# A two-layer MetaFormer block: later squares of weights, image pairs in the last expert phase, and sums with 32 moving columns

## The edit

It has three parts. The eight weight squares that stood ahead of ScalarE's copy of the attention's result stand behind it. In the second mixture, group 1 is processed by image pairs: all 16 experts for the first two images of the group, then all 16 for the other two. One chunk is then one expert with the 128 rows of a pair and all four hidden chunks (12 up matmuls of 128 columns in place of 6 of 256, 12 down matmuls as before), two experts share one bank, one YS buffer and one store, and the eight gathers of the first pair wait for its rows alone. Sums over partitions by TensorE move 32 columns of ones in place of one; ScalarE reads one of every 32 result columns.

```diff
-                        last = mm(V(g)[:, j:j + 1], tile(SQ, g, j), c("inv"), start=True, stop=True)
+                        last = mm(V(g)[:, j * WIDE:(j + 1) * WIDE], tile(SQ, g, j), c("ones")[:, 0:WIDE],
+                                  start=True, stop=True)
...
-                    mm(U(g)[:, j:j + 1], tile(Q2, g, j), c("ones")[:, 0:1], start=True, stop=True)
+                    mm(U(g)[:, j * WIDE:(j + 1) * WIDE], tile(Q2, g, j), c("ones")[:, 0:WIDE], start=True, stop=True)
                 for j in range(TL):
-                    last = mm(U(g)[:, TL + j:TL + j + 1], tile(SQ, g, j), c("ones")[:, 0:1], start=True, stop=True)
+                    last = mm(U(g)[:, (TL + j) * WIDE:(TL + j + 1) * WIDE], tile(SQ, g, j), c("ones")[:, 0:WIDE],
+                              start=True, stop=True)
...
-                        last = mm(V(g)[:, BANK + b:BANK + b + 1], tile(XC, g, t), c("ones")[:, 0:1],
-                                  start=j == 0, stop=j == TPI - 1)
+                        last = mm(V(g)[:, BANK + b * WIDE:BANK + (b + 1) * WIDE], tile(XC, g, t),
+                                  c("ones")[:, 0:WIDE], start=j == 0, stop=j == TPI - 1)
...
-            squares(SQUARES[("attention", 0)])
             for g in range(G):
                 act.wait_ge(attn_done, g + 1)
                 op(SQ[:, g, :], V(g), ACT.Identity, bias=s("bv")).then_inc(attn_ready, 1)
+            squares(SQUARES[("attention", 0)])
...
+            def up_pair(t):
+                q, e = divmod(t - CHUNKS // 2, E1)
+                pe.wait_ge(w_low, 2 * (L1.id + e + 1))
+                bank, at = 4 + t % 2, (E1 + e) * L1.SPU + q * P
+                for k in range(HC):
+                    for n, (wp, xp) in enumerate(PARTS):
+                        last = mm(psum[:, bank * BANK + k * P:bank * BANK + (k + 1) * P], weight(L1, e, wp, k * P),
+                                  XG[:, xp, at:at + P], start=n == 0, stop=n == 2)
+                return last
+
+            def down_pair(t):
+                e, at = t % E1, (6 + t // 2 % 2) * BANK + t % 2 * P
+                for ch in range(HC):
+                    for n, (hp, wp) in enumerate(PARTS):
+                        last = mm(psum[:, at:at + P],
+                                  HT[:, t // 2 % 2, hp, (t % 2 * HC + ch) * P:(t % 2 * HC + ch + 1) * P],
+                                  weight(L1, e, wp, HID + ch * P), start=t % 2 == 0 and ch == 0 and n == 0,
+                                  stop=ch == HC - 1 and n == 2, skip_group_check=True)
+                return last
...
+                elif u >= L1.E:
+                    first = L1.id + 2 * u % E1
+                    v_.tensor_tensor(YS[:, v, 0:2 * P].rearrange("p (t d) -> p t d", d=P),
+                                     psum[:, bank * BANK:bank * BANK + 2 * P].rearrange("p (t d) -> p t d", d=P),
+                                     y_scale[:, first:first + 2].unsqueeze(2).broadcast_to([P, 2, P]), ALU.mult
+                                     ).then_inc(ys_ready[1], 1)
...
-                    for v in range(2):
-                        pool.wait_ge(ys_stored[i][v], 16 * (g + 1) * L.E // 2)
                     for j in range(TL):
+                        if j == 0 or (i == 1 and g == 1 and j == TL // 2):
+                            units = (g + 1) * L.E - (L.E // 2 if i == 1 and g == 1 and j == 0 else 0)
+                            for v in range(2):
+                                pool.wait_ge(ys_stored[i][v], 16 * units // 2)
                         for k, buf in ((0, GA), (1, GB)):
-                            gather(buf[:, g], row[:, g, k, :], y_rows[i][g], j, gathered[g][j // 2])
+                            if i == 1 and g == 1:
+                                q = j // (TL // 2)
+                                gather(buf[:, g], row[:, g, k, :], pair_rows[q], j,
+                                       gathered[g][j // 2], E1 * P)
+                            else:
+                                gather(buf[:, g], row[:, g, k, :], y_rows[i][g], j, gathered[g][j // 2])
```

More of the change, by code:

```diff
@@ L13 @@
 BANK = 512
+WIDE = 32
 G = 2
@@ L119, in metaformer @@
         W16 = WF[:].bitcast(F16)
-        image_at = sb("image_at", [P, 2, TL])
+        image_at = sb("image_at", [P, 3, TL])
         spare = sb("spare", [P, 4])
@@ L267, in metaformer @@
         CHUNKS = G * E0 * HC
+        pair_rows = [y_rows[1][1][0:E1 * P, :], y_rows[2][0][0:E1 * P, :]]
         def with_ticks(mixture, others):
@@ L330, in weights, with store_pair @@
                     sp.dma_start(WF[:, at + k, :], src).then_inc(w_loaded[n], 16)
+            def store_pair(u):
+                q, e = divmod(2 * (u - E1), E1)
+                sp.wait_ge(ys_ready[1], u + 1)
+                sp.dma_start(pair_rows[q][e * P:(e + 2) * P, :].rearrange("(t p) d -> p t d", p=P),
+                             YS[:, u % 2, 0:2 * P].rearrange("p (t d) -> p t d", d=P)).then_inc(ys_stored[1][u % 2], 16)
             def store_rows(L, i, u):
@@ L362, in _ @@
                     sp.dma_start(WF[:, BATCH[2][2] + k, :], l1w[EARLY + k]).then_inc(w_loaded[2], 16)
-            for u in range(G * E1):
+            for u in range(E1):
                 store_rows(L1, 1, u)
+            for u in range(E1, G * E1):
+                store_pair(u)
                 if u == G * E1 - 4:
@@ L562, in down, with chunk1_pairs @@
                 return last
+            def up_pair(t):
[16 more added lines that the diff above has]
+                return last
+            def chunk1_pairs(t):
+                c = t - LAG[1]
+                if CHUNKS // 2 <= c < CHUNKS:
+                    pe.wait_ge(lo_ready[1], c + 1)
+                    if c % 2 == 0:
+                        pe.wait_ge(ys_ready[1], c // 2 - 1)
+                    done = down_pair(c)
+                    if c % 2 == 1:
+                        done.then_inc(y_done[1], 1)
+                if CHUNKS // 2 <= t < CHUNKS:
+                    if t == CHUNKS // 2:
+                        pe.wait_ge(xgh_ready[1], 2 * IMG)
+                        pe.wait_ge(xgl_ready[1], 2 * IMG)
+                    pe.wait_ge(lo_ready[1], t - 1)
+                    up_pair(t).then_inc(up_done[1], 1)
             def chunk(L, i, t):
                 ns = HC // L.CPS
+                if i == 1 and t - LAG[1] >= CHUNKS // 2:
+                    return chunk1_pairs(t)
                 if LAG[i] <= t < CHUNKS + LAG[i]:
@@ L573, in chunk @@
                         done.then_inc(y_done[i], 1)
+                if i == 1 and t >= CHUNKS // 2:
+                    return chunk1_pairs(t)
                 if t < CHUNKS:
@@ L714, in token_squares, with sums @@
                        TOK(g)[:, h * TL // NH:(h + 1) * TL // NH, 0:P], ACT.Square).then_inc(sq_ready[g], 1)
+            def sums(columns):
+                return columns.rearrange("p (n w) -> p n w", w=WIDE)[:, :, 0]
             def std(n, g, eps):
@@ L718, in std @@
                 if n % 2 == 0:
-                    op(STD[:, g, :], V(g)[:, 0:TL], ACT.Sqrt, bias=eps_of[eps]).then_inc(std_ready[g], 1)
+                    op(STD[:, g, :], sums(V(g)[:, 0:TL * WIDE]), ACT.Sqrt, bias=eps_of[eps], scale=1.0 / P
+                       ).then_inc(std_ready[g], 1)
                 else:
@@ L777, in _ @@
                 act.wait_ge(qsum_done, g + 1)
-                op(qs[:, g, 0:2, :].rearrange("p a t -> p (a t)"), U(g)[:, 0:2 * TL], ACT.Copy)
-                op(qs[:, g, 2, :], U(g)[:, TL:2 * TL], ACT.Sqrt).then_inc(qroot, 1)
+                op(qs[:, g, 0:2, :].rearrange("p a t -> p (a t)"), sums(U(g)[:, 0:2 * TL * WIDE]), ACT.Copy)
+                op(qs[:, g, 2, :], sums(U(g)[:, TL * WIDE:2 * TL * WIDE]), ACT.Sqrt).then_inc(qroot, 1)
             for g in range(G):
@@ L785, in _ @@
                 act.wait_ge(kvsum_done, g + 1)
-                op(kn[:, g, 0, :], V(g)[:, BANK:BANK + IMG], ACT.Sqrt).then_inc(kroot, 1)
+                op(kn[:, g, 0, :], sums(V(g)[:, BANK:BANK + IMG * WIDE]), ACT.Sqrt).then_inc(kroot, 1)
                 high_weights(3 + 2 * g)
-            squares(SQUARES[("attention", 0)])
             for g in range(G):
@@ L945, in _ @@
                     v_.memset(image_at[:, i, b * TPI:(b + 1) * TPI], float(b * cap))
+                    if i == 1:
+                        v_.memset(image_at[:, 2, b * TPI:(b + 1) * TPI], float(b % 2 * cap))
             dve.wait_ge(loaded, 16)
@@ L1115, in gates @@
                 v_.scalar_tensor_tensor(out=rowwise(flat(rt, g, 6, 2, E), E), in0=ids,
-                                        scalar=float(L.SPU), in1=rowwise(flat(mk, g, 0, 2, E), E), op0=ALU.mult,
+                                        scalar=float(P if i == 1 and g == 1 else L.SPU), in1=rowwise(flat(mk, g, 0, 2, E), E), op0=ALU.mult,
                                         op1=ALU.mult)
@@ L1124, in gates @@
                     last.then_inc(rows_ready[g], 1)
-                    rows(L, i, slot, top, row[:, g], 0, rs[:, g, 6:8, :], chained).then_inc(rows_ready[g], 1)
```

(5 more changed lines are left out.)

## What the kernel has to compute

```python
x = x + attention(_ln_c(x), Wqkv, bqkv, Wln, bln)      # squares of q and k, normalised
t = to_tokens(x)
t = t + experts0(_ln_t(t), gate_w, w1, b1, w2, b2)     # 8 experts, the 2 best per token, gelu
x = from_tokens(t)
x = x + fire(_ln_c(x), w_sq, w_1x1, w_3x3)             # squeeze, 1x1 and 3x3, relu
t = to_tokens(x)
t = t + experts1(_ln_t(t), w_gating, w1, w2)           # 16 experts, the 2 best per token, relu
# experts1: an expert takes at most 64 tokens of one image
hidden = relu(einsum('ebcd,edh->ebch', expert_inputs, w1))
expert_outputs = einsum('ebch,ehd->ebcd', hidden, w2)
output = einsum('ebcd,bnec->bnd', expert_outputs, combine)
```

## Baseline

| quantity | value |
| --- | --- |
| median of three runs | 448.42 us |
| profiled execution: its own time, its span | 453.0 us, 451.2 us |
| mean granted TensorE clock | 0.875 of full speed |
| busy share: PE, DVE, ACT, POOL | 76%, 62%, 53%, 19% |
| granted clock 28 to 44 us, 44 to 60 us, 60 to 80 us, 80 to 100 us | 0.82, 0.54, 0.89, 0.67 |
| PE busy in the 17 us from 400 to 417 us | 17.00 us, clock 1.00 |
| PE busy in the 21 us from 424 to 445 us | 6.17 us, clock 0.50 |
| POOL busy in the 21 us from 424 to 445 us | 15.58 us, 16 instructions |

### Its profile

How to read it: one execution, slowest core, us unless ns; L and a number is a source line. 1 busy time by engine, 2 the same in 40 slices (tenths; PEclk the granted TensorE clock), 3 DMA queues, 4 the chain that set the end, 5 groups by cost and what they waited for, 6 DMA issues and landing times. The chain is left out here.

```text
span 451.2 us, 7652 instructions
## 1 busy us (share of the span) xinstructions
PE 340.7 (76%) x3013; PEld 257.1 (57%) x3013; DVE 278.3 (62%) x494; ACT 237.8 (53%) x395; POOL 84.2 (19%) x76
## 2 busy tenths in 40 slices
PE   5999883911867996898988736699895889999233
PEld 2979872511234564565763532488484658999233
DVE  1137384394469879999865576568658757656200
ACT  3358358255576776888465633749534354434000
POOL 0000000000003000037800005750000002770372
PEclk9696598665899999999999967999998899999755
DMA  7991000000000101115530001220000101331321
GB/s 284 413 408 50 2 0 0 0 1 4 1 1 1 46 25 48 48 49 176 149 97 2 23 25 47 52 56 24 14 25 14 34 25 48 96 84 48 99 70 52
DMA packets 25417, 29.81 MB, mean 66 GB/s; under 512 B 2336, under 2 KB 20896, under 8 KB 25376
## 3 DMA queue, kind: packets, MB, share of 16 engines
q1 hardware_dynamic: 23328, 25.06, 16.6%
q0 software_dynamic: 2048, 4.20, 3.6%
HBM read 19.82 MB, written 9.44 MB: 65 GB/s over the span
## 5 line engine op out<-in xcount | busy, mean ns | idle before, releaser
L558 PE MATMUL psum<-WF,HTF 128*128 128x128 f16 x1536 | 108.9, 222 | 19.0 <-DVE HTF L1174 17.0
L558 PEld LDWEIGHTS psum<-WF,HTF 128*128 128x128 f16 x1536 | 96.9, 100 | 41.6 <-DVE HTF L1174 24.9
L548 PE MATMUL psum<-XGF,WF 128*128 128x256 f16 (+1 forms) x576 | 105.2, 311 | 10.3 <-DVE HTF L1183 5.9
L1379 POOL DMA_INDIRECT XC<-y_rows,row x32 | 33.1, 1033 | 215.9 <-DMA y_rows<-YS 207.4
L1183 DVE SCALAR_TENSOR_TENSOR HTF<-psum,HTF 128x512 f16<-128x512 f32 x64 | 44.0, 690 | 36.7 <-ACT HTF L847 36.5
L548 PEld LDWEIGHTS psum<-XGF,WF 128*128 128x128 f16 x576 | 51.1, 99 | 24.9 <-DVE HTF L1183 7.8
L832 ACT ACTIVATE H<-psum,sm,pre_scale 128x512 f32<-128x512 f32 x64 | 49.3, 774 | 28.6 <-PE psum L548 28.5
L847 ACT ACTIVATE HTF<-psum 128x512 f16<-128x512 f32 x64 | 38.0, 595 | 49.3 <-PE psum L548 49.3
L1174 DVE SCALAR_TENSOR_TENSOR HTF<-H,hid_scale,HTF 128x1024 f16<-128x1024 f32 x32 | 42.5, 1330 | 8.0 <-ACT HTF L838 4.9
L801 ACT ACTIVATE XGF<-psum 128x1024 f16<-128x1024 f32 x24 | 24.5, 1021 | 30.5 <-PE psum L530 29.8
L1379 POOL DMA_INDIRECT SQ<-y_rows,row x32 | 34.9, 1090 | 9.8 <-issue 9.8
(11 more groups left out here) (169 smaller groups left out, 460.3 us busy)
## 6 DMA issues: line engine op xcount, KB each, us to landing
WF<-in_l1w SPq DMA_DIRECT2D x16, 512.0 KB, 15.0
WF<-in_l0w SPq DMA_DIRECT2D x8, 512.0 KB, 11.4
y_rows<-YS SPq DMA_DIRECT2D x16, 256.0 KB, 2.3
y_rows<-YS SPq DMA_DIRECT2D x32, 128.0 KB, 1.8
X<-in_x SPq DMA_DIRECT2D x2, 512.0 KB, 5.3
out<-X SPq DMA_DIRECT2D x4, 256.0 KB, 2.5
sm<-in_small SPq DMA_DIRECT2D x1, 638.5 KB, 7.5
cst<-in_const SPq DMA_DIRECT2D x1, 576.0 KB, 9.2
```

What stands on the lines that cost most here:

```text
L548: last = mm(psum[:, bank * BANK + k * L.SPU:bank * BANK + (k + 1) * L.SPU], weight(L, e, wp, (st * L.CPS + k) * P), XG[:, xp, u * L.SPU:(u ...
L558: last = mm(psum[:, bank * BANK + t * P:bank * BANK + (t + 1) * P], HT[:, v, hp, ch * L.SPU + t * P:ch * L.SPU + (t + 1) * P], weight(L, e ...
L1379: nc.gpsimd.indirect_dma_start(out=buf[:, j, :], out_offset=None, in_=src, in_offset=bass.IndirectOffsetOnAxis(ap=at[:, j:j + 1], axis=0), ...
```

## Timing with the edit

The kernel after takes 433.81 us (median of 4 timed executions, 433.09 to 438.98), the kernel before 450.25 us on the same chip (4 executions, 446.86 to 452.90). The medians are 16.4 us apart. In a second comparison, timed later, the medians were 432.60 us (6 executions) and 450.69 us (11 executions), ratio 0.959 (0.954 to 0.965). The profiled execution of the kernel after is its slowest one, 438.98 us with a span of 437.2 us, so its rows stand for about 5 us more than the median.

The account below looks back on a forecast made before the run. Three stretches bounded by different things: GpSimd's gathers in the tail, ScalarE's squares while TensorE idles, TensorE's lowered clock around the sums. 448.4 - 10.4 - 5.9 - 3 - 3 = 426.1 us; 8 times in 10 between 419 and 434.

Parts of the forecast that it names:

- The tail: After the last expert rows: first eight gathers issued from about 405 us, eight fewer remain, 8 x 1.30 = 10.4 us gone.
- nothing else runs behind the last rows: End of the kernel: after about 423 us GpSimd issues 16 gathers, and nothing else runs until the last has landed.
- the pair's smaller matmuls: Last expert stage: twelve matmuls of 128 columns take 0.67 us, as six of 256 do; a chunk stays near 1.33 us.
- the rival forecast of some 463 us: Last stage: 768 matmuls show weight loads, 0.100 for 0.056 us, adding 34 us; slower by over 1% got 0.02.
- the 3 us of the sums: 35 to 60 us: 32 columns may hold the clock up, about 6 us, a bit over even odds, counted as 3 us.
- The squares: Attention's copy: eight ScalarE squares put behind it end at about 81 us; 5.9 us of TensorE's idle time gone.
- close to when ScalarE is next needed: After the attention's copy: the moved squares end at about 81 us, near ScalarE's next work; no loss was counted.
- 3 us of clock: Eight projection matmuls, 6.75 us at the lower level, should keep 2.4 GHz after a gap under 2 us: about 3 us.
- The price is small: Last expert stage: working by pairs leaves a chunk near 1.33 us, so no loss was set against the 10.4 us.

## Afterwards

### Why the prediction was right and where it was wrong

The forecast was 426 us, 22 us faster, with a range of 419 to 434 us; measured were 433.8 us, 16.4 us faster. The direction and the two main mechanisms were right. The sizes of their net gains were not, and for the third part both place and size were off.

The main cause of the outcome is that two waits became shorter. The tail behind the last expert rows was one gather every 1.30 us, sixteen in a row. With image pairs eight of them are issued while TensorE still multiplies, and the time from the last write of rows to the end fell from 30.7 to 20.2 us. And ScalarE no longer puts eight squares of weights in front of the copy that the projection waits for: from the attention's value product to the token products (which bring its result into the tokens' layout for the first mixture) it is 12.3 us in place of 21.3 us with that line moved alone. With the pairs alone the kernel took 440.2 us beside 451.8 us (ratio 0.978), with the squares moved alone 445.8 us (ratio 0.985), and with both but one column in the sums 438.2 us.

- The tail was forecast to lose eight gathers, 10.4 us, with the first eight issued from about 405 us on at a small price. They are issued from 398.5 us on, and the gain is 10.5 us. But 1.9 to 2.1 us are lost ahead of it, which the forecast did not have: the third last store of rows takes 3.5 to 4.0 us in place of 1.8 to 1.9 us, and the last write waits for its buffer. With the two HBM regions of the pairs exchanged it took 2.04 us, in one execution; with the image stores moved out of its way it still took 3.75 us. The net is some 8.5 us. That nothing else runs behind the last rows was not exact: TensorE was busy for 6.17 of the 21 us from 424 to 445 us.
- That the pair's smaller matmuls would cost nothing was right: twelve with 128 columns took 0.67 us, 56 ns each, where the rival forecast of some 463 us feared 100 ns (463 us leaves out the 3 us of the sums; with them it is 460 us). The Trainium skill, TensorE: Matmul & The Clock Gate, section Back-to-back issue gap, gives about 81 ns for each matmul in a stream of weight loads and matmuls with 128 columns. By that figure the pairs' 768 matmuls would take an estimated 19 us more than they did; the trace does not agree, and it decides.
- The squares were forecast to end at about 81 us, "close to when ScalarE is next needed", for 5.9 us and 3 us of clock. Both terms came, 8.9 us together. But the point was not close: by the forecast's own terms the projection would end at about 79.73 + 6.75 - 5.9 - 3 = 77.6 us, and in the kernel before ScalarE begins on the token products' result 1.1 us after they start (86.31 and 87.44 us). The sum of the squared tokens started 4.3 us behind the token products and not 2.7 us. That leaves 7.3 us at this point, and in five of the eight profiles with the squares moved another 1.5 to 3.5 us are lost behind it, where the mean granted clock of ten microseconds is 0.70 to 0.74 and in the others 1.00.
- The 32 columns were to hold the clock through 35 to 60 us, 6 us at a bit over even odds, counted as 3 us. The clock did not hold: in every profile it fell while the sums of q ran. What goes with them is that it comes back sooner. The granted clock at 40 to 57 us is 0.50 to 0.52 in all five profiles with one column in the attention's sums, and 0.70 to 0.74 in four of the six with 32. And they count a second time where the forecast did not look, in the variance sums at 11 to 16 us. With the attention's sums at 32 columns, one column in the variance sums took 438.1 us and 32 took 432.6 us in the same comparison. Where the clock is full from 15 to 25 us, the first product of q starts at 19.5 to 20.4 us, where it is at its lower level at 24.6 to 25.1 us, and in the three profiles between at 21.8 to 22.8 us. With one column everywhere the kernel took 438.2 us, with 32 in the variance alone 436.2 us, in both 433.8 and 432.6 us: 4 to 6 us, more than the 3 us counted, so that the size of this term came near by another way than the forecast's.

The step that failed is the sum of the two waits at their full length, 10.4 + 5.9 + 3 = 19.3 us, with nothing set against them for what they run into. "The price is small" left out the slow store, 1.9 to 2.1 us, and "close to when ScalarE is next needed" left out 1.6 us directly behind the squares. The traces of these two parts keep 8.5 + 7.3 = 15.8 us at the places where they act. What became of that is seen when the whole span is cut at the same events (back products are those that add the gathered rows into the image), in the profiled execution of the kernel before and the two of the kernel after:

| stretch, us | before | after, first profile | after, second profile |
| --- | --- | --- | --- |
| start to the first product of q | 24.6 | 25.1 | 21.8 |
| to the value product | 40.4 | 42.4 | 37.9 |
| to the token products | 21.3 | 11.5 | 12.3 |
| to VectorE's sum of the squared tokens | 2.7 | 4.3 | 4.3 |
| to group 0's last back product | 313.5 | 313.8 | 316.7 |
| to the last write of YS | 18.0 | 19.9 | 20.0 |
| to the end of the span | 30.7 | 20.2 | 20.1 |
| span | 451.2 | 437.2 | 433.1 |

In the first profile the two waits give their full gain, but the clock came back later than in the kernel before and the first 67 us are 2.4 us longer, so the 32 columns gave nothing there: 14.0 us. In the second the clock came back sooner, the first two rows are 5.4 us shorter, and 3.2 us of that and of the squares' gain are lost again in the long middle stretch: 18.1 us. So what is missing between the 20.2 us that the parts add up to (15.8 and the columns' 4.4) and the 16.4 and 18.1 us of the medians is of the size of what the clock gives and takes from one execution to the next. For the medians themselves this is not shown, since only one execution of each run has a profile. Executions of the kernel before alone lie up to 9 us apart, and 13 of 35 are in the faster of two clusters, so a median of a few of them moves by some of that; the 448.4 us from which the forecast subtracted became 450.25 us with one execution more.

The two profiles of the unchanged kernel after have a granted clock of 0.51 and 0.83 from 15 to 25 us, and of 0.50 and 0.71 from 40 to 57 us. The Trainium skill, TensorE: Matmul & The Clock Gate, section What's actually happening, calls the number of matmuls that a kernel runs at the lower level before the clock rises "run-variable". The trace agrees, and here the same holds for stretches behind the start: the same program has its clock at other moments in another execution.

### What to carry to other kernels

When work is moved out of one wait, follow it to where it lands: eight squares of 0.75 us each, taken out of one wait of TensorE, made it 5.9 us shorter and made a new wait of 1.6 us in front of the next short operation of ScalarE. A tail of gathers is cut by making whole rows ready for part of the tokens early, not by faster gathers, and here the split cost TensorE next to nothing, since a matmul of 128 columns was done every 56 ns beside weight loads that the profile shows at 98 ns each. Where the granted clock changes from one execution to the next, judge a change by many timed executions and the clock of several profiles, and cut the whole span at the same events in each: by its first profile alone this kernel would have shown that 32 columns do nothing.

### What the runs showed that was not expected

- Sums by TensorE with one moving column of ones and with 32 take the same time in fp32 (1.84 and 1.87 us for sixteen records at full clock, 3.55 and 3.60 us at the lower level), but behind the 32 the clock was higher more often: full from 15 to 25 us in 4 of 6 profiles against 1 of 5, and partly back from 40 to 57 us in 4 of 6 against 0 of 5. The first pair of counts is too small to show it without the timed executions (438.1 against 432.6 us).
- The third last of the 128 KB stores of rows lands in 3.5 to 4.0 us in all seven profiles with pairs in the order of the change, and in 1.8 to 1.9 us in the three without pairs; with the two HBM regions exchanged it was 2.04 us, in one profile. The cause is open.
- The executions of the kernel before fall into two clusters, 446.7 to 449.0 us and 450.2 us and more. A start of the first product of q that is 5 us earlier or later, by the clock and not by the program, is of the size to make them; it is not shown that it does, since the kernel before has one profile.
- A clock that comes back early can be paid for later: in the five profiles with the granted clock at 0.70 to 0.74 some 40 to 50 us behind the sum of the squared tokens, the middle of the kernel is 1.5 to 3.5 us longer than in the six where it is 1.00 (315.0 to 317.0 us against 313.2 to 313.8 us). The cause is open.
